# A two-layer interaction network on one core: the order of work inside a tile changed on four engines, and the first layer run two tiles ahead

## The chip, the core and the metric

One NeuronCore of one Trainium2 chip. The metric is the device time of one execution in microseconds, first to last instruction and what lies around them.

## The reference

For each sample and each of K = 32 channels, a score matrix of 40 x G products is put through a softmax over its 40 rows f, weighted by `x0_wv`, and multiplied by a weight matrix of (40 G) x 200. Layer 0 has G = 40, layer 1 has G = 200 and takes layer 0's output; the two outputs are summed over k.

```python
for wq, wk, wv, cw in params:                 # two layers
    x0_wk = inputs * wk; x0_wv = inputs * wv  # (512, 40, 32)
    xi_wq = res * wq                          # (512, G, 32)
    phi = einsum('bfk,bgk->bkfg', x0_wk, xi_wq)
    alpha = softmax(phi, axis=2)              # over f
    x = alpha * transpose(x0_wv)[..., None]
    out = einsum('bkc,cj->bjk', x.reshape(B, K, -1), cw[0])   # j = 200
    outs.append(out); res = out
return concatenate(outs, axis=1).sum(axis=-1)
```

All of it is float32; the output is 512 x 400.

## The kernel before

The 512 x 32 pairs (b, k) are cut into 128 tiles of 128 pairs (4 samples). Each of five engines has its own instruction list, written out by hand; they meet in semaphores. `tiles_of` runs an engine's `body(t, s)` for the tiles t = -6 to 3 unrolled, for 4 to 121 in a loop of two tiles per turn (`Fori`, s = t % 2), and for 122 to 129 unrolled.

In the body of tile t each engine works on several tiles at once, as the stages are staggered:

- **Layer 0, tile t + 3 to t + 5.** GpSimd: `products0` (L630), `args0` (the score products, L638, and the subtraction of the row maximum, L642), and after VectorE's sum and reciprocal `weight0` (L660, L662). VectorE: `max0` (four small operations, L715 to L723), `sum0_of` (L727), `recip0` (L733). ScalarE: `exp0` (L513). TensorE: 13 transposes (`l0_transpose`, L381, in four rounds that ScalarE copies out, L519) and 13 products with cw0 (`l0_product`, L389), then the sum over k (`l0_ksum`, L395).
- **q, tile t + 2.** Layer 0's output times wq is split into bf16 parts for layer 1 in three steps of VectorE (`q_stage` 0: L743; 1: L747, L748; 2: L751, L752) and two pairs of casts on ScalarE (`q_cast`). All operands of steps 1 and 2 lie in SBUF. SyncE stores the parts (`write_q`) and loads them in another layout (`read_q`, L225) into q_st, beside the a_diag operand (`load_a`, 16 small loads, L213).
- **Layer 1's scores, tile t.** TensorE makes 2 halves of 10 chunks (`arg_chunk`, L320), ScalarE their exponentials into E (`exps`, L508), with three PSUM banks between them.
- **Layer 1's softmax and sum, tiles t - 1 and t - 2.** TensorE: `sums` (L336, 40 matmuls for each half), VectorE: `reciprocal` (L757 to L767: the reciprocal and its split into three bf16 parts, `part_step` counts them), TensorE: four `spread` products (L347) that put the reciprocal on all partitions in the one bank psB, VectorE: four `normalise` operations (L772, E times psB), TensorE: two `ksum` (L362, L367) with v_st, which GpSimd builds (`build_v`, L621), into psZ. ScalarE's `z_copy` (L557) takes psZ to SBUF, SyncE stores it (`store_z`).

TensorE's order in a body is written out: between the chunks stand the pieces of the other stages. `spread(t - 1, 0, 0)` comes after the first two transpose rounds, `spread(t - 1, 0, 1)` after product 4, `spread(t - 1, 1, 0)` after the first ksum of the second half, `spread(t - 1, 1, 1)` at the end. Each spread waits until the normalise before it has read psB:

```python
pe.wait_ge(part_step, 4 * (t + 1))          # spread: all three parts
if pos(2 * i + p):
    pe.wait_ge(norm_done, 2 * i + p)
```

VectorE's body: `reciprocal`, `normalise` (0,0), (0,1), q step 1, `max0`, (even tiles) `a_bounds`, q step 2, `sum0_of`, `recip0`, `normalise` (1,0), (1,1), q step 0. GpSimd's body: (even) `a_rows` 0, `products0`, `build_v`, (even) `a_rows` 1, `weight0`, (even) `a_rows` 2, `args0`. SyncE's body: `load_a`, `read_q`, `store_ks`, `store_z`, `write_q`, (odd) `write_a`.

Before the tiles, SyncE loads the inputs and constants in one queue; cw0 goes to 124 partitions, cw1 to 125 in three pieces, one early and two near the end, where their space comes free. After the tiles z is loaded back 128 rows at a time (`load_z`) and multiplied by cw1 (transposes L492, products L482).

Of the kernel before, what the change touches and what calls it, by code (L numbers as in the profile page):

```python
# [5 lines left out]
B, F, K, J = 512, 40, 32, 200  # L6
# [28 lines left out]
FIRST, LOOP0, LOOP1, END = -6, 4, 122, TILES + 2  # L35
# [14 lines left out]
def cin_kernel(nc, x_rows, x_units, w_rows, wv_units, cw0, cw1, ident_d, sum_f, bcast_k, sum_k, col_mask, diag_m, out):  # L50
# [3 lines left out]
    with ExitStack() as ctx:  # L54
# [116 lines left out]

        def tiles_of(engine, body, between=None):
# [14 lines left out]
        N_CONST = 8  # L187

        @block.sync
        def _(sp):  # L190
            sp.dma_start(w_sb[:], w_rows).then_inc(loaded_w, 16)
            sp.dma_start(x_all[:, 0:X_FIRST * F], x_rows[:, 0:X_FIRST * F]).then_inc(loaded_x, 16)
            for dst, src in ((ident[:], ident_d), (ones_f[:], sum_f), (bck_f, bcast_k), (ones_k[:], sum_k),
                             (cmask[:], col_mask), (wvu[:], wv_units)):
                sp.dma_start(dst, src).then_inc(loaded, 16)
            sp.dma_start(cw0_sb[0:CH0, 0:NCH0 - 1, :], cw0[0:CH0 * (NCH0 - 1)].rearrange("(c p) j -> p c j", p=CH0)).then_inc(loaded, 16)
            sp.dma_start(cw0_sb[0:C0 - CH0 * (NCH0 - 1), NCH0 - 1, :], cw0[CH0 * (NCH0 - 1):C0]).then_inc(loaded, 16)
            sp.dma_start(x_all[:, X_FIRST * F:NX], x_rows[:, X_FIRST * F:NX]).then_inc(loaded_x_rest, 16)
# [62 lines left out]
            def load_cw1(c0, c1):  # L261
                sp.dma_start(bigf[0:CH1, c0 * J:c1 * J], cw1[:, c0 * J:c1 * J]).then_inc(loaded_cw1, 16)
# [10 lines left out]
            def between(t):  # L273
                if t == -1:
# [36 lines left out]
        def _(pe):  # L311
# [28 lines left out]
            def spread(t, h, p):  # L340
                i = 2 * t + h
                pe.wait_ge(part_step, 4 * (t + 1))
                if pos(2 * i + p):
                    pe.wait_ge(norm_done, 2 * i + p)
                for j in range(2):
                    for n in range(3):
                        mm = nc.tensor.matmul(psB[:, j * G:(j + 1) * G], bck[:, h, 2 * p + j, :], r_part[:, n, :],  # L347
                                              start=n == 0, stop=n == 2)
# [50 lines left out]
            def body(t, s):  # L399
                T = t + 3  # L400
                s_of[0] = 1 - s
                for h in range(2):
                    n = 2 * t + h
                    e = (2 * s + h) % 4

                    def chunks(*cs):
                        if live(t):
                            for c in cs:
                                arg_chunk(n, c, h, s)

                    if h == 0 and live(t):
                        group_ready(t, s)
                    chunks(0, 1)
                    if h == 0 and live(t + 2):
                        l0_ksum(t + 2)
                    chunks(2)
                    if h == 0:
                        if live(t - 1):
                            sums(t - 1, 1, (e + 3) % 4)
                        if live(t - 2):  # L420
                            ksum(t - 2, 1, s, (e + 1) % 4)
                        chunks(3, 4, 5)
                        if live(T):
                            l0_transpose(T, 0)
                            l0_transpose(T, 1)
                        if live(t - 1):
                            spread(t - 1, 0, 0)
                        chunks(6)
                        if live(T):
                            l0_transpose(T, 2)  # L430
                            l0_transpose(T, 3)
                        chunks(7)
                        if live(T):
                            l0_product(T, 0, 2)
                        chunks(8)
                        if live(T):
                            l0_product(T, 2, 4)
                        if live(t - 1):
                            spread(t - 1, 0, 1)
                        chunks(9)  # L440
                        if live(T):
                            l0_product(T, 4, 5)
                    else:
                        if live(t):
                            sums(t, 0, (e + 3) % 4)
                        if live(t - 1):
                            ksum(t - 1, 0, 1 - s, (e + 1) % 4)
                            spread(t - 1, 1, 0)
                        chunks(3, 4, 5)
                        if live(T):  # L450
                            l0_product(T, 5, 7)
                        chunks(6)
                        if live(T):
                            l0_product(T, 7, 9)
                        chunks(7)
                        if live(T):
                            l0_product(T, 9, 11)
                        chunks(8)
                        if live(T):
# [415 lines left out]
```

## Time and profile before

| | us |
|---|---|
| median of 3 runs | 2844.2 |
| lowest, highest | 2839.99, 2844.56 |
| the profiled execution, its own time | 2851.44 |
| its span, first to last instruction | 2849.5 |
| TensorE matmul busy in the span | 2702.4 (95%) |
| VectorE, ScalarE, GpSimd busy | 2107.5, 1877.5, 1899.0 |
| mean granted TensorE clock | 0.984 |

The page's busy shares are means over three stretches: a start of some 100 us, the loop, and an end of some 150 us with the products of layer 1. Times in the rows are those of the profiled execution, from the span's start. PE is TensorE's matmul, PEld its weight load, DVE is VectorE, ACT ScalarE, POOL GpSimd, SPq SyncE's queue. In a row of the timeline, neighbours of one kind are merged (x4), and the bracket is the idle time of the engine before it with what ended it.

### The profile page before, as it was taken

The numbers are of one execution on the slowest core, as the hardware profiler recorded it, in microseconds if no ns is written. First come the engines' busy times: TensorE is split into PE (matmuls) and PEld (weight loads), VectorE is DVE, ScalarE is ACT, GpSimd is POOL, SyncE is SP. The second block draws the span as 40 slices with busy tenths as digits, with TensorE's granted clock in tenths as the row PEclk, the third lists the DMA queues.
The fourth block names the chain that finished last, engine by engine and source line by source line (L and its number), as shares of the span: only waits on it lengthen the run. The fifth ranks groups of instructions, "written<-read, shape, count | busy, mean of one in ns | idle before, by whom it ended". The sixth has DMA issues, their size and how long they took to land.

```text
span 2849.5 us, 103040 instructions
## 1 busy us (share of the span) xinstructions
PE 2702.4 (95%) x34688; PEld 2206.9 (77%) x34688; DVE 2107.5 (74%) x2697; ACT 1877.5 (66%) x4353; POOL 1899.0 (67%) x1353
## 2 busy tenths in 40 slices
PE   3899999999999999999999999999999999999679
PEld 3678787878777878787787778787878787887479
DVE  4678887888777878787878778787878787876500
ACT  2677777776767676767676767676777777775322
POOL 6777777777777777777777776767676767673000
PEclk8999999999999999999999999999999999999889
DMA  5222222222222222222222222222222222223494
GB/s 155 67 57 54 54 54 55 54 54 53 56 53 54 53 55 54 57 50 57 52 59 48 60 49 60 48 61 48 61 47 61 48 61 47 60 54 85 89 168 86
DMA packets 418487, 177.96 MB, mean 62 GB/s; under 512 B 338771, under 2 KB 417683, under 8 KB 417811
## 3 DMA queue, kind: packets, MB, share of 16 engines
q1 hardware_dynamic: 418442, 177.34, 27.5%
q8 instruction: 31, 0.51, 0.1%
q14 instruction: 14, 0.11, 0.0%
HBM read 96.39 MB, written 80.77 MB: 62 GB/s over the span
## 4 chain that ended last, share of the span: by engine, by line
PE 80%; ACT 8%; issue 6%; SPq 2%; DMA 2%; DVE 1%; POOL 1%; ACTq 0%; DVEq 0%; POOLq 0%
PE psM L389 18%; PE psS L336 16%; PE psA L320 14%; PE psZ L362 12%; PE psB L347 8%; ACT E L508 5%; ACT y0T L519 3%; PE psZ L482 3%; PE psM L381 3%; PE psZ L367 3%; PE psM L395 2%; PE psM L492 1%; DMA cw_sb<-cw 1%; SPq L270 1%; SPq L213 1%
## 5 line engine op out<-in xcount | busy, mean ns | idle before, releaser
L508 ACT ACTIVATE E<-psA 128x400 f32<-128x400 f32 x2560 | 1174.2, 507 | 527.0 <-PE psA L320 513.0
L772 DVE TENSOR_TENSOR E<-E,psB 128x2000 f32<-128x2000 f32 x512 | 1138.3, 2223 | 360.9 <-PE psB L347 360.9
L320 PE MATMUL psA<-q_st,a_diag 128*128 128x200 bf16 x5120 | 746.7, 252 | 24.0 <-ACT E L508 13.6
L389 PE MATMUL psM<-cw_sb,y0T 124*128 124x200 f32 (+1 forms) x3328 | 732.9, 341 | 0.0
L660 POOL TENSOR_TENSOR arg<-arg,rec 128x1600 f32<-128x1600 f32 x128 | 368.5, 2879 | 452.3 <-DVE rec L733 452.3
L320 PEld LDWEIGHTS psA<-q_st,a_diag 128*128 128x128 bf16 x5120 | 510.2, 119 | 158.2 <-ACT E L508 65.4
L389 PEld LDWEIGHTS psM<-cw_sb,y0T 124*128 124x128 f32 (+1 forms) x3328 | 534.5, 192 | 0.3 <-ACT y0T L519 0.2
L336 PE MATMUL psS<-E,ones_f 128*32 128x200 f32 x10240 | 491.1, 337 | 0.1
L662 POOL TENSOR_TENSOR arg<-arg,s 128x1600 f32<-128x1600 f32 x128 | 467.4, 3651 | 10.0
L336 PEld LDWEIGHTS psS<-E,ones_f 128*32 128x32 f32 x10240 | 306.6, 110 | 122.2 <-issue 0.6
L362 PE MATMUL psZ<-E,v_st 128*32 128x200 f32 x8192 | 396.1, 334 | 5.0 <-DVE E L772 5.0
L642 POOL TENSOR_TENSOR arg<-arg,m 128x1600 f32<-128x1600 f32 x128 | 368.7, 2881 | 21.4 <-POOL arg L638 20.2
L347 PE MATMUL psB<-r_part,bck 128*128 128x200 bf16 x3072 | 352.2, 251 | 26.9 <-DVE E L772 11.1
L638 POOL TENSOR_TENSOR arg<-s 128x1600 f32<-128x1600 f32 x128 | 369.6, 2888 | 0.1
L347 PEld LDWEIGHTS psB<-r_part,bck 128*128 128x128 bf16 x3072 | 245.6, 98 | 128.7 <-issue 94.5
L362 PEld LDWEIGHTS psZ<-E,v_st 128*32 128x32 f32 x8192 | 266.2, 110 | 88.4 <-DVE E L772 6.6
L381 PE MATMUL psM<-ident,arg 128*124 128x128 f32 (+1 forms) x1664 | 257.1, 282 | 63.8 <-DMA cw_sb<-cw 31.3
L727 DVE TENSOR_REDUCE sum<-arg 128x40 f32<-128x1600 f32 x128 | 232.9, 1820 | 85.7 <-ACT arg L513 85.7
L519 ACT COPY y0T<-psM 124x512 f32<-124x512 f32 (+1 forms) x512 | 248.7, 521 | 64.5 <-PE psM L381 64.4
L621 POOL TENSOR_TENSOR v_st<-big,wv_mask 128x256 f32<-128x256 f32 (+1 forms) x512 | 220.9, 464 | 59.3 <-PE psZ L367 59.3
L381 PEld LDWEIGHTS psM<-ident,arg 128*124 128x124 f32 (+1 forms) x1664 | 186.8, 141 | 94.1 <-ACT y0T L519 39.0
L757 DVE RECIPROCAL psS<-psS 128x200 f32<-128x200 f32 x128 | 181.3, 1417 | 59.7 <-PE psS L336 59.7
(47 smaller groups left out, 1971.9 us busy)
## 6 DMA issues: line engine op xcount, KB each, us to landing
q_st<-q_parts SPq DMA_DIRECT2D x256, 200.0 KB, 3.6
a_diag<-a_parts SPq DMA_DIRECT2D x2048, 3.8 KB
q_parts<-q_out SPq DMA_DIRECT2D x128, 250.0 KB, 2.0
E<-z_dram SPq DMA_DIRECT2D x16, 1000.0 KB, 12.3
q_parts<-q_out SPq DMA_DIRECT2D x128, 100.0 KB, 2.0
z_dram<-zS SPq DMA_DIRECT2D x512, 25.0 KB, 1.6
z_dram<-zS SPq DMA_DIRECT2D x512, 12.5 KB, 1.4
q_parts<-q_out SPq DMA_DIRECT2D x128, 50.0 KB, 1.8
```

The lines of the kernel that those rows point to most:

```text
L320: mm = nc.tensor.matmul(psA[:, bank, j * G:(j + 1) * G], a_diag[:, s, u, :, fa], q_st[:, s, u, :], start=True, stop=True)
L336: mm = nc.tensor.matmul(psS[32 * ul:32 * ul + 32, 0:G], ones_f[:, h], E[:, e, fa, ul * G:(ul + 1) * G], start=h == 0 and fa == 0, stop=h = ...
L347: mm = nc.tensor.matmul(psB[:, j * G:(j + 1) * G], bck[:, h, 2 * p + j, :], r_part[:, n, :], start=n == 0, stop=n == 2)
L362: nc.tensor.matmul(psZ[32 * fa:32 * fa + 32, a * G:(a + 1) * G], v_st[:, s, unit(h, ul), fa, :], E[:, e, fa, ul * G:(ul + 1) * G], start=h ...
L381: mm = nc.tensor.transpose(psM[0:n, bank, (c - lo) * P:(c - lo + 1) * P], arg0[:, s_of[0], c * CH0:c * CH0 + n], ident[:])
L389: mm = nc.tensor.matmul(psM[:, 0, 0:J], y0T[0:n, c, :], cw0_sb[0:n, c, :], start=i == 0, stop=i == NCH0 - 1)
L508: nc.scalar.activation(E[:, e, c // 2, (c % 2) * 2 * G:(c % 2 + 1) * 2 * G], psA[:, ARG_BANK[c], 0:2 * G], ACT.Exp).then_inc(exp_done, 1)
L638: nc.gpsimd.tensor_tensor(a3, s0[:, s, 0].unsqueeze(2).to_broadcast((P, F, F)), s0[:, s, 1].unsqueeze(1).to_broadcast((P, F, F)), ALU.mult ...
L642: nc.gpsimd.tensor_tensor(a3, a3, m0[:].unsqueeze(2).to_broadcast((P, F, F)), ALU.subtract).then_inc(arg0_done, 1)
L660: nc.gpsimd.tensor_tensor(a3, a3, rec0[:].unsqueeze(2).to_broadcast((P, F, F)), ALU.mult).then_inc(norm0_done, 1)
L662: nc.gpsimd.tensor_tensor(a3, a3, s0[:, s, 2].unsqueeze(1).to_broadcast((P, F, F)), ALU.mult).then_inc(y0_done, 1)
L772: v.tensor_tensor(x, x, psB[:, 0:2 * G].unsqueeze(1).to_broadcast((P, FA, 2 * G)), ALU.mult).then_inc(norm_done, 1)
```

## The change

- **TensorE.** `body` is cut into `head` (up to product 8, behind chunk 6 of the second half) and `rest`; the loop runs `rest(t)`, `head(t + 1)`, so that its jump stands between chunks 6 and 7 of a second half and no longer between two tiles. The order of the pieces is the same. A tile's first spread waits for the parts of the reciprocal one by one, with the parts as its outer loop.
- **VectorE.** q steps 1 and 2 stand before `normalise` (0,0) and (0,1), and `z_copy` comes from ScalarE to behind `normalise` (0,1).
- **ScalarE.** The second pair of q casts takes `z_copy`'s place in the first half; `exp0` stands right behind the second half's first three exps.
- **SyncE.** `store_ks` and `write_q`, for tile t + 1, come between `load_a` and `read_q` of the same tile; the x rows beyond the first 8 tiles are loaded after body 0.
- **Layer 0** runs two tiles ahead of layer 1 instead of three: its index is one lower on every engine (T = t + 2), and the bodies begin at t = -5.
- **Loads.** cw0 and cw1 are padded to 128 rows on the host, cw0 is loaded second of the constants.

```diff
-FIRST, LOOP0, LOOP1, END = -6, 4, 122, TILES + 2
+FIRST, LOOP0, LOOP1, END = -5, 4, 122, TILES + 2
...
+            with engine.Fori(LOOP0 // 2, LOOP1 // 2) as pair:
+                for s in range(2):
+                    rest(pair * 2 + s, s)
+                    head(pair * 2 + s + 1, 1 - s)
...
-            for dst, src in ((ident[:], ident_d), (ones_f[:], sum_f), (bck_f, bcast_k), (ones_k[:], sum_k),
-                             (cmask[:], col_mask), (wvu[:], wv_units)):
+            for dst, src in ((ident[:], ident_d), (cw0_sb[:], cw0), (ones_k[:], sum_k), (ones_f[:], sum_f),
+                             (cmask[:], col_mask), (wvu[:], wv_units), (bck_f, bcast_k)):
...
                     load_a(t + 1, 1 - s)
+                    store_ks(t + 1)
+                    write_q(t + 1, 1 - s)
                     read_q(t + 1, 1 - s)
-                if live(t + 2):
-                    store_ks(t + 2)
...
-                if live(t + 2):
-                    write_q(t + 2, s)
...
-                sp.dma_start(bigf[0:CH1, c0 * J:c1 * J], cw1[:, c0 * J:c1 * J]).then_inc(loaded_cw1, 16)
+                sp.dma_start(bigf[:, c0 * J:c1 * J], cw1[:, c0 * J:c1 * J]).then_inc(loaded_cw1, 16)
...
-                pe.wait_ge(part_step, 4 * (t + 1))
                 if pos(2 * i + p):
                     pe.wait_ge(norm_done, 2 * i + p)
-                for j in range(2):
-                    for n in range(3):
+                for n in range(3):
+                    if h == 0 and p == 0:
+                        pe.wait_ge(part_step, 4 * t + (1, 3, 4)[n])
+                    for j in range(2):
...
-                        if live(t + 2):
-                            ks_copy(t + 2)
-                            q_cast(t + 2, s, 0)
+                        if live(t + 1):
+                            ks_copy(t + 1)
+                            q_cast(t + 1, 1 - s, 0)
...
-                        if live(t - 2):
-                            z_copy(t - 2, s)
+                        if live(t + 1):
+                            q_cast(t + 1, 1 - s, 1)
...
-                        if live(t + 2):
-                            q_cast(t + 2, s, 1)
-                        if live(t + 4):
-                            exp0(t + 4, s)
+                        if live(t + 3):
+                            exp0(t + 3, 1 - s)
...
                 if r:
                     reciprocal(t - 1)
+                if live(t + 1):
+                    q_stage(t + 1, 1 - s, 1)
+                if r:
                     normalise(t - 1, 0, 0, 2 * (1 - s))
+                if live(t + 1):
+                    q_stage(t + 1, 1 - s, 2)
+                if r:
                     normalise(t - 1, 0, 1, 2 * (1 - s))
-                if live(t + 2):
-                    q_stage(t + 2, s, 1)
-                if live(t + 5):
-                    max0(t + 5, 1 - s)
+                if live(t - 2):
+                    z_copy(t - 2, s)
+                if live(t + 4):
+                    max0(t + 4, s)
...
-                if live(t + 2):
-                    q_stage(t + 2, s, 2)
-                if live(t + 4):
-                    sum0_of(t + 4, s)
-                    recip0(t + 4)
+                if live(t + 3):
+                    sum0_of(t + 3, 1 - s)
+                    recip0(t + 3)
```

## Rows read from the trace of the kernel before

**Rows 1.** Window: us, busy us (instructions) of PE, PEld, DVE, ACT, POOL; clock, DMA share, GB/s.
```profile
1000.00:1400.00 400.00, 393.90 (x5214) 319.76 (x5216) 319.66 (x414) 283.45 (x661) 290.17 (x208) 1.00 0.24 55
```

**Rows 2.** Timeline, an odd tile: start us, duration us, engine, line, [idle before <-releaser].
```profile
1401.20 1.42 DVE L757 RECIPROCAL psS<-psS 128x200 f32<-128x200 f32 x1 [0.27 <-PE psS L336]
...
1402.74 0.37 DVE L761 CAST r_part<-psS 128x200 bf16<-128x200 f32 x1
...
1403.95 0.37 DVE L767 TENSOR_TENSOR r_part<-psS,r_part 128x200 bf16<-128x200 f32 x1
...
1405.17 2.24 DVE L772 TENSOR_TENSOR E<-E,psB 128x2000 f32<-128x2000 f32 x1 [0.85 <-PE psB L347]
...
1407.73 0.68 PE L347 MATMUL psB<-r_part,bck 128*128 128x200 bf16 x6
...
1408.45 2.24 DVE L772 TENSOR_TENSOR E<-E,psB 128x2000 f32<-128x2000 f32 x1 [1.03 <-PE psB L347]
...
1408.62 1.91 ACT L508 ACTIVATE E<-psA 128x400 f32<-128x400 f32 x4 [0.50 <-PE psA L320]
1408.77 1.73 POOL L621 TENSOR_TENSOR v_st<-big,wv_mask 128x256 f32<-128x256 f32 x4
...
1410.60 0.42 DVE L747 SCALAR_TENSOR_TENSOR qf<-qf,amn 128x200 f32<-128x200 f32 x1
...
1411.20 1.31 PEld L362 LDWEIGHTS psZ<-E,v_st 128*32 128x32 f32 x32
...
1411.86 1.55 ACT L513 ACTIVATE arg<-arg 128x1600 f32<-128x1600 f32 x1
...
1413.44 1.82 DVE L727 TENSOR_REDUCE sum<-arg 128x40 f32<-128x1600 f32 x1 [0.81 <-ACT arg L513]
```

**Rows 3.** Timeline, the end of that tile and the next one's start.
```profile
1415.78 2.88 POOL L660 TENSOR_TENSOR arg<-arg,rec 128x1600 f32<-128x1600 f32 x1 [5.29 <-DVE rec L733]
...
1417.85 0.46 PEld L347 LDWEIGHTS psB<-r_part,bck 128*128 128x128 bf16 x6 [0.17 <-DVE E L772]
...
1418.68 0.33 PEld L320 LDWEIGHTS psA<-q_st,a_diag 128*128 128x128 bf16 x4 [0.38 <-ACT E L508]
...
1421.66 1.42 DVE L757 RECIPROCAL psS<-psS 128x200 f32<-128x200 f32 x1 [0.57 <-PE psS L336]
...
1422.34 2.88 POOL L638 TENSOR_TENSOR arg<-s 128x1600 f32<-128x1600 f32 x1
...
1425.39 2.88 POOL L642 TENSOR_TENSOR arg<-arg,m 128x1600 f32<-128x1600 f32 x1 [0.17 <-POOL arg L638]
```

**Rows 4.** Timeline of the prologue: GpSimd and VectorE side by side.
```profile
58.15 2.17 DVE L747 SCALAR_TENSOR_TENSOR qf<-qf,amn 128x200 f32<-128x200 f32 x1 [0.79 <-ACT qf L540]
60.17 3.56 POOL L662 TENSOR_TENSOR arg<-arg,s 128x1600 f32<-128x1600 f32 x1
60.24 3.71 DVE L748 TENSOR_TENSOR qf<-qf,q_out 128x200 f32<-128x200 f32 x1
```

**Rows 5.** Timeline and one window of the start (columns as rows 1 and 2).
```profile
3.75 0.43 POOL L630 TENSOR_TENSOR s<-big,w_sb 128x120 f32<-128x120 f32 x1 [3.30 <-DMA big<-x_rows]
...
31.33 2.25 PE L381 MATMUL psM<-ident,arg 128*124 128x128 f32 x9 [31.33 <-DMA cw_sb<-cw]
...
83.97 1.97 PE L381 MATMUL psM<-ident,arg 128*124 128x128 f32 x8 [8.64 <-POOL arg L662]
...
35.00:40.00 5.00, 4.88 (x27) 4.57 (x26) 2.22 (x2) 2.26 (x4) 0.33 (x1) 1.00 1.09 387
```

**Rows 6.** Timeline of the last tiles.
```profile
2618.77 0.54 PE L320 MATMUL psA<-q_st,a_diag 128*128 128x200 bf16 x4 [2.84 <-DMA q_st<-q_parts]
2619.83 3.46 PE L336 MATMUL psS<-E,ones_f 128*32 128x200 f32 x40
...
2682.22 0.49 ACT L557 COPY zS<-psZ 128x400 f32<-128x400 f32 x1 [4.27 <-PE psZ L367]
...
2687.02 2.24 DVE L772 TENSOR_TENSOR E<-E,psB 128x2000 f32<-128x2000 f32 x1 [0.86 <-PE psB L347]
```

More of the change, by code:

```diff
@@ L397, in _ @@
             s_of = [0]
[L399 to L419, printed above, removed]
-                        if live(t - 2):
[L421 to L459, printed above, removed]
-                            l0_product(T, 11, NCH0)
-                        chunks(9)
-                        if live(t - 1):
-                            spread(t - 1, 1, 1)
@@ new lines, in chunks, with head @@
+            def chunks(t, s, h, *cs):
+                if live(t):
+                    for c in cs:
+                        arg_chunk(2 * t + h, c, h, s)
+            def head(t, s):
+                T = t + 2
+                s_of[0] = s
+                if live(t):
+                    group_ready(t, s)
+                chunks(t, s, 0, 0, 1)
+                if live(t + 1):
+                    l0_ksum(t + 1)
+                chunks(t, s, 0, 2)
+                if live(t - 1):
+                    sums(t - 1, 1, (2 * s + 3) % 4)
+                if live(t - 2):
+                    ksum(t - 2, 1, s, (2 * s + 1) % 4)
+                chunks(t, s, 0, 3, 4, 5)
+                if live(T):
+                    l0_transpose(T, 0)
+                    l0_transpose(T, 1)
+                if live(t - 1):
+                    spread(t - 1, 0, 0)
+                chunks(t, s, 0, 6)
+                if live(T):
+                    l0_transpose(T, 2)
+                    l0_transpose(T, 3)
+                chunks(t, s, 0, 7)
+                if live(T):
+                    l0_product(T, 0, 2)
+                chunks(t, s, 0, 8)
+                if live(T):
+                    l0_product(T, 2, 4)
+                if live(t - 1):
+                    spread(t - 1, 0, 1)
+                chunks(t, s, 0, 9)
+                if live(T):
+                    l0_product(T, 4, 5)
+                chunks(t, s, 1, 0, 1, 2)
+                if live(t):
+                    sums(t, 0, 2 * s)
+                if live(t - 1):
+                    ksum(t - 1, 0, 1 - s, (2 * s + 2) % 4)
+                    spread(t - 1, 1, 0)
+                chunks(t, s, 1, 3, 4, 5)
+                if live(T):
+                    l0_product(T, 5, 7)
+                chunks(t, s, 1, 6)
+                if live(T):
+                    l0_product(T, 7, 9)
@@ L465, in between, with rest @@
+            def rest(t, s):
+                T = t + 2
+                chunks(t, s, 1, 7)
+                if live(T):
+                    l0_product(T, 9, 11)
+                chunks(t, s, 1, 8)
+                if live(T):
+                    l0_product(T, 11, NCH0)
+                chunks(t, s, 1, 9)
+                if live(t - 1):
+                    spread(t - 1, 1, 1)
             def between(t):
@@ L469, in between @@
                     pe.wait_ge(bck_ready, 1)
-            tiles_of(pe, body, between)
+            turned_tiles_of(pe, head, rest, between)
             zb = E[:].rearrange("p (n s) a g -> p n (s a g)", n=2)
             pe.wait_ge(loaded_cw1, 48)
+            pe.wait_ge(z_copied, TILES)
             for n in range(B // P):
@@ L550, in a_casts @@
                 nc.scalar.copy(a_part[:, n], a_row[:]).then_inc(a_cast, 1)
[L552 to L557 removed]
             def body(t, s):
[L560 removed]
+                T = t + 2
                 for h in range(2):
```

69 lines of the change are left out of this document (43 added, 26 removed).

## The prediction

> **What bounds the kernel now.** I read the windows of the whole run first: between 1000 and 1400 us TensorE is busy 393.9 of 400 us at full granted clock, VectorE 319.7, ScalarE 283.5, GpSimd 290.2 [rows 1]. TensorE sets the pace, at some 20.3 us for one of the 128 tiles: two of VectorE's reciprocals open two neighbouring tiles 20.46 us apart [rows 2, 3]. The other engines have 5 to 7 us of slack per tile, but the slack lies in certain places, and what counts is who stands on whom there. So I read one tile in the timeline, as a frame whose zero is VectorE's reciprocal (1401.20 for an odd tile, 1421.66 for the even one behind it).
>
> In the odd frame VectorE ends its last part of the reciprocal at 3.12 (1403.95 + 0.37), idles 0.85, runs normalise (0,0) from 3.97 to 6.21, idles 1.03 for the second spread, and runs normalise (0,1) from 7.25 [rows 2]. The change puts the q operations into these two holes. They are holes of VectorE, not of GpSimd: GpSimd multiplies by the reciprocal from 1415.78, and behind it, with no wait of note, come the argument product (1422.34) and the subtraction of the maximum (1425.39 to 1428.27). In the next frame, counted from 1421.66, the last two stand at 0.68 and at 3.73 to 6.61 [rows 3]. GpSimd is free where the q operations stand today, at 1410.60: its v_st work ended at 1410.50 [rows 2].
>
> That matters because of the prologue. An L748 that began at 60.24 took 3.71 us beside GpSimd's L662 (60.17 to 63.73) and ended 0.22 after it; an L747 at 58.15 took 2.17 [rows 4]; alone L747 takes 0.42 [rows 2]. The operations with two SBUF inputs are the ones that stood still; the normalise, with one input in PSUM, keeps its 2.24 us beside GpSimd [rows 2, 3]. The Trainium skill (page "SBUF — State Buffer", section "Who interferes with whom") says the same, that a VectorE instruction with two SBUF inputs and a GpSimd instruction that reads SBUF exclude each other for a whole instruction, the first issued going first; the trace agrees.
>
> **The change, part by part, in the loop.**
>
> (a) *Start of GpSimd's chain.* With q's second step gone, exp0 on ScalarE follows the four exps at once: 1408.62 + 1.91, less the 0.09 by which neighbours overlap, is 1410.44 (normalise (0,1) ends 1410.69, L747 starts 1410.60); it ends 1411.99 instead of 1413.41 [rows 2]. VectorE is there in time: from 1410.60 to 1412.63 it now does q and the small max, and in place of q's four operations it does one copy. The row sum thus starts 1.42 us earlier, and GpSimd's multiplication at 14.58 - 1.42 = 13.16 of the frame.
>
> (b) *TensorE's own gains.* The last spread waits 0.17 for normalise (1,0) [rows 3]; that comes 1.4 us earlier, so the wait goes, worth some 0.13 of matmul time. At the loop's end, TensorE's next weights come 0.38 late [rows 3]; this is charged to ScalarE, but only the pair boundary has it. The turned loop puts the jump behind four long f32 products; I take 0.33 per pair as saved, bounds 0 and 0.38. The Trainium skill ("Runtime: NRT & Kernel Launch", section "Instruction fetch mechanics") says that a taken branch outside the fetched window must wait for its target; by it the turn saves nothing and the sum would be 19 us higher. No row here shows it at another place. The spread by parts gains TensorE nothing: it comes before a transpose that waits for ScalarE's copies anyway.
>
> (c) *The copy of z.* It leaves ScalarE, where nobody waits for it, for VectorE, behind normalise (0,1). No row has this copy there. A 200 wide PSUM operation takes 0.37, a 2000 wide one 2.24 [rows 2], so 400 take 0.57 (bounds 0.50 and 0.65). Normalise ends its turn at 1410.60, the copy ends 1411.17, and TensorE's ksum of the tile before wanted to load at 1411.20: with 0.03 to 0.06 of signalling (the row sum starts 0.03 behind exp0) it loses about 0.04 per tile (0 to 0.15), 5 us in all.
>
> (d) *q's first step at 3.04.* The even frame: the odd tile's length is now 20.46 - 0.13 - 0.33 + 0.04 = 20.04. The subtraction L642 follows the multiplication by 1425.39 - 1415.78 = 9.61, so it starts at 13.16 + 9.61 - 20.04 = 2.73 and runs to 5.61. L747 is issued at 3.04, 0.3 us too late. It ends 5.83; L748 then stands behind a small GpSimd product (a_rows; an estimate of 0.35, from L630's 0.43 for 120 columns [rows 5]) and ends at 6.4. Normalise (0,0) starts at 6.35 instead of 3.97, and TensorE's second spread, which had come 0.1 us after it, waits 2.3 us for the only psB bank. Everything of the frame moves by that, exp0 and GpSimd too. In the odd frame GpSimd has one more operation (0.35) before its arguments: the multiplication at 15.54 of a frame of 22.3, so L642 is ready at 15.54 + 9.96 - 22.34 = 3.16. L747 (3.04) goes first, L642 second, L748 (3.38) waits until 6.3: 2.4 us. The margins are 0.3 and 0.2 us. If L638 ended later than 3.04, both q operations would slip in ahead of L642.
>
> About 123 frames have both: 123 x 2.35 = 289 us. This price is bounded below by 0 and above by 123 x 2.9 (a whole L642).
>
> (e) *q's second step* and its casts on ScalarE: in a stalled frame behind GpSimd's short work, free. In an unstalled one they meet the v_st products (1.73 long [rows 2]); two waits of up to 0.65 push normalise (0,1) by some 0.65.
>
> (f) *SyncE.* write_q now stands between load_a and read_q, with the wait for q's last step and for the store in the queue; store_z and write_a are behind it. q ends at 7.2 of an unstalled frame and 9.3 of a stalled one; issue, store, issue and load take an estimated 8 us, so q_st is there at 15.2 or 17.3, and the next tile wants it at 17.0 or 19.3 (1418.68 less the jump's wait [rows 3]). Nothing, with 1.8 us to spare.
>
> **Start.** Today the first transposes wait for cw0 until 31.33 and body 0's, the fourth set, run at 83.97 [rows 5]. Bulk loads on 128 rows ran at 387 GB/s [rows 5], so cw0 is there by some 15 us and GpSimd decides: x at 3.75, a_rows first (3 us), arguments 5.95, exp 1.55, sum to multiplication 2.34, weights 6.56 [rows 2, 3] give 23; two further sets at that chain's 16.4 give 56 for body 0, whose set is now the third. Saved 27 us (15 to 30, since q's path to the first q_st is nearly as long).
>
> **Tail.** A bulk load on 125 rows delays q_st, and TensorE waits 2.84, after which 40 matmuls take 3.46 [rows 6]; that is the lower clock level, and up to half of it, 1.7, is lost: -4.5. Against it, z's last but one copy was made by ScalarE at 2682.22 and now follows a normalise that began 2687.02 [rows 6]: 6.6 later, and the final loads with it. The last weight load no longer sits in their way; I let the two cancel (-5 to +7).
>
> **TensorE's clock.** After the idle 2.84 us it ran at the lower level (1.2 GHz) for the 40 matmuls, up to 1.7 lost [rows 6]. A stall of 2.3 per tile may do that in none or in all of 123 frames, 0 to 209 us. The one row is for a longer gap, so I take a quarter, 52 us.
>
> **Sum.** 289 - 16 (wait, 123 x 0.13) - 19 (jump, 59 x 0.33) + 5 - 27 - 4.5 + 52 = +280. The profiled execution took 2851.4 us, 7 above the median of 2844.2; against that median the forecast is 2844 + 280, rounded down to 3120 us.
>
> **Rivals.**
> *Only every other frame stalls* (the 0.2 margin fails): 62 x 2.3 + 61 x 0.65 = 182, with half the clock term, 26, less 61 for all the gains and the copy: 2990 us. For it: the margin. Against: the order of issue, as far as rows 4 tell.
> *The q operations slip through, only the second step meets v_st*: 123 x 0.65 = 80 - 61 = +19, about 2860 us. Needs GpSimd 0.5 us later in every frame.
> *No exclusion in the loop, the holes are filled for nothing*: 2844 - 61, some 2783 us, faster. It happens if L642 begins after 3.6 of the frame, where today's phase (3.73) would put it; that is what speaks for it. Against: part (a) moves it forward by 1.4.
> *The change doesn't do what it says* (the jump costs as much in its new place): +19 on any of these.
>
> **How the numbers follow.** Both frames 0.50; every other frame 0.19; slipping through 0.10; no exclusion 0.17; the clock low in nearly every frame, above 3260, 0.04. The likeliest case alone has 2990 to 3260. The range 2845 to 3260 leaves out the no-exclusion case, the lower edge of the third and the last. A measurement here tells 0.2%, some 6 us, from no change. Faster: 0.17 + 0.03 = 0.20; same 0.03; slower 0.77.
>
> **What would show it.** Right: L747 or L748 with a mean of 2 to 3 us in the groups, VectorE's wait for them nowhere named, TensorE's idle time before L347 at the second spread 2 us per tile, "released by" the normalise; exp0 straight behind the exps. The first transposes near 23 us, body 0's near 57. Wrong: L747 and L748 near 0.42 and 0.36, a tile of 20.05 us, and L642 starting beyond 3.6 of the frame.

## The result and the profile after

| | us |
|---|---|
| before, median of 4 runs | 2844.4 |
| after, median of 4 runs (lowest, highest) | 3076.5 (3074.65, 3080.67) |
| ratio, 95% interval | 1.0819 (1.080 to 1.0838) |
| the profiled execution after, its span | 3072.8 |

The changed kernel is 8.2% slower. Its page has one row that did not stand among the costly ones before. L752 is the first instruction of q step 1 (L747 before), L753 the second, L777 the normalise, L361 the spread.

```profile
PE 2764.1 (90%) x34688; PEld 2229.5 (73%) x34688; DVE 2435.2 (79%) x2825; ACT 1821.5 (59%) x4225; POOL 1925.9 (63%) x1353
...
PE 61%; DVE 23%; issue 11%; ACT 2%; POOL 1%; DVEq 1%; DMA 1%; SPq 1%; ACTq 0%; POOLq 0%
...
L361 PE MATMUL psB<-r_part,bck 128*128 128x200 bf16 x3072 | 354.7, 252 | 213.2 <-DVE E L777 211.7
...
L752 DVE SCALAR_TENSOR_TENSOR qf<-qf,amn 128x200 f32<-128x200 f32 x128 | 308.6, 2411 | 6.8 <-ACT qf L553 5.4
```

A 200 wide operation that takes 0.42 us alone [rows 2] now has a mean of 2.41, 128 times. VectorE's busy time counts it as work, so its higher share is no work. TensorE, which had 393.9 of 400 us, has this (columns as in [rows 1]; the granted clock is the third from the right):

```profile
1000.00:1400.00 400.00, 365.05 (x4749) 292.80 (x4748) 339.45 (x392) 248.88 (x581) 268.48 (x189) 0.98 0.22 49
```

The timeline of two neighbouring tiles, which answers to [rows 2, 3]:

```profile
1398.67 1.42 DVE L762 RECIPROCAL psS<-psS 128x200 f32<-128x200 f32 x1 [0.39 <-PE psS L349]
...
1400.43 2.88 POOL L646 TENSOR_TENSOR arg<-arg,m 128x1600 f32<-128x1600 f32 x1 [0.17 <-POOL arg L642]
...
1401.81 1.73 DVE L752 SCALAR_TENSOR_TENSOR qf<-qf,amn 128x200 f32<-128x200 f32 x1
...
1403.90 2.23 DVE L777 TENSOR_TENSOR E<-E,psB 128x2000 f32<-128x2000 f32 x1
...
1406.18 0.69 PE L361 MATMUL psB<-r_part,bck 128*128 128x200 bf16 x6 [0.83 <-DVE E L777]
...
1413.08 2.88 POOL L665 TENSOR_TENSOR arg<-arg,rec 128x1600 f32<-128x1600 f32 x1 [1.92 <-DVE rec L738]
...
1419.80 1.42 DVE L762 RECIPROCAL psS<-psS 128x200 f32<-128x200 f32 x1 [0.39 <-PE psS L349]
...
1422.99 2.88 POOL L646 TENSOR_TENSOR arg<-arg,m 128x1600 f32<-128x1600 f32 x1 [0.17 <-POOL arg L642]
...
1423.01 3.07 DVE L752 SCALAR_TENSOR_TENSOR qf<-qf,amn 128x200 f32<-128x200 f32 x1
1426.01 0.60 DVE L753 TENSOR_TENSOR qf<-qf,q_out 128x200 f32<-128x200 f32 x1
1426.53 2.22 DVE L777 TENSOR_TENSOR E<-E,psB 128x2000 f32<-128x2000 f32 x1
...
1428.82 1.18 PE L361 MATMUL psB<-r_part,bck 128*128 128x200 bf16 x6 [2.33 <-DVE E L777]
```

In both frames L752 ends some 0.2 us behind GpSimd's subtraction L646 (1403.54 against 1403.31, 1426.08 against 1425.87). In the second frame GpSimd is ahead by 0.02 us, and VectorE stands for the whole of it; in the first it is ahead by 1.4, and only the rest is lost. The normalise follows, and TensorE's second spread follows that. One of two neighbouring tiles is of the one kind, the next of the other; 20 tiles from 1398.67 on take 447.83 us, 22.39 each. Frames of the kind that begins at 1419.80 are alike through the whole loop: L646 starts 3.15 to 3.20 us behind the reciprocal, and TensorE waits 2.30 to 2.35. Frames of the other kind are not: L646 starts at 0.94 to 2.61, L752 lasts 0.90 to 2.56, and TensorE waits between nothing and 1.67 us, 0.97 in the mean of 59 frames.

Behind the wait of 0.83 the second spread takes 0.69 us, behind the wait of 2.33 it takes 1.18. The windows of those stretches show why, again in the third column from the right:

```profile
1406.20:1408.00 1.80, 1.74 (x16) 1.44 (x16) 1.57 (x3) 0.81 (x2) 0.00 (x0) 1.00 0.24 91
...
1428.80:1431.00 2.20, 2.18 (x11) 1.89 (x12) 1.48 (x3) 0.50 (x1) 0.00 (x0) 0.50 0.35 128
1431.00:1434.00 3.00, 3.00 (x55) 2.08 (x56) 2.40 (x6) 2.51 (x4) 0.00 (x0) 0.81 0.28 66
1434.00:1440.00 6.00, 6.00 (x75) 5.13 (x68) 4.32 (x3) 2.94 (x7) 3.34 (x2) 1.00 0.47 100
```

A granted clock of 0.50 is the lower level, 1.2 GHz of 2.4. After this longer idle time TensorE has it for 2.20 us and, by the mean of 0.81, for some 1.1 of the next 3.00; it does there in 3.3 us what takes 1.7 at the full clock.

The clock does not fall behind every such wait, and what it takes is mostly given back. Here are two pairs of tiles, each tile from its reciprocal to the next one:

```profile
1510.09:1532.71 22.62, 20.09 (x273) 16.24 (x269) 19.35 (x22) 13.88 (x33) 15.14 (x11) 1.00 0.22 51
1532.71:1554.67 21.96, 20.09 (x273) 16.25 (x269) 19.06 (x24) 14.01 (x34) 14.91 (x12) 1.00 0.21 48
1554.67:1578.91 24.24, 21.70 (x273) 16.84 (x269) 19.50 (x21) 13.90 (x33) 16.73 (x11) 0.93 0.21 48
1578.91:1599.24 20.33, 20.08 (x273) 16.24 (x269) 17.44 (x23) 13.90 (x34) 13.29 (x12) 1.00 0.23 51
...
1541.04 0.69 PE L361 MATMUL psB<-r_part,bck 128*128 128x200 bf16 x6 [1.65 <-DVE E L777]
```

Both pairs open with a wait of 2.31 us. In the first the clock stays at 1.00, and the next tile waits 1.65. In the second it falls, the same 273 matmuls are busy 1.61 us longer, and the next tile has no wait at all: L646 starts 25.20 us behind the pair's first reciprocal in either pair (1535.29 and 1579.87), so that it stands at 2.58 of the next frame in the one and at 0.96 in the other. Either pair takes 44.6 us. In the loop the clock falls in 35 of 59 pairs. The 24 others all take 44.6 us, the 35 take 44.5 to 45.7, 44.9 in the mean. What decides whether it falls, no run here shows.

The waits of TensorE between 400 and 2400 us, where before there had been one group of 8.4 us (psA for ScalarE's exponentials), columns us in total, times, longest:

```profile
PE psB L361 <- DVE E L777: 146.3, 83, 2.3
PE psM L395 <- ACT y0T L532: 15.0, 89, 0.2
```

Start and end, against [rows 5, 6]:

```profile
23.26 2.23 PE L395 MATMUL psM<-ident,arg 128*124 128x128 f32 x9 [23.26 <-POOL arg L667]
...
56.74 1.91 PE L395 MATMUL psM<-ident,arg 128*124 128x128 f32 x8
...
2909.25 1.41 DVE L762 RECIPROCAL psS<-psS 128x200 f32<-128x200 f32 x1
...
2917.89 0.57 DVE L783 COPY zS<-psZ 128x400 f32<-128x400 f32 x1
...
2918.60 2.90 PE L376 MATMUL psZ<-E,v_st 128*32 128x200 f32 x32 [2.91 <-DVE zS L783]
```

Body 0's transposes come at 56.74 instead of 83.97, 27.2 us earlier. From the last tile's reciprocal to the end it is 3072.8 - 2909.25 = 163.6 us; before it was 2849.5 - 2680.1 = 169.4. The wait for q_st at 2618 is gone; with the slow matmuls behind it that is some 4.4 us. The spans differ by 3072.8 - 2849.5 = 223.3 us; so the loop lost 223.3 + 27.2 + 5.8 + 4.4 = 261 us, and the ends gave 37 back.

### The profile page after: what moved, and what is told of

It is laid out like the page before. It is cut to its first block, busy times and chain, and to the rows that moved or that the text cites. A ratio compares the mean times of both kernels' runs of the same rounds, so it can differ in the third digit from the quotient of the medians.

```text
span 3072.8 us, 103128 instructions
## 1 busy us (share of the span) xinstructions
PE 2764.1 (90%) x34688; PEld 2229.5 (73%) x34688; DVE 2435.2 (79%) x2825; ACT 1821.5 (59%) x4225; POOL 1925.9 (63%) x1353
## 4 chain that ended last, share of the span: by engine, by line
PE 61%; DVE 23%; issue 11%; ACT 2%; POOL 1%; DVEq 1%; DMA 1%; SPq 1%; ACTq 0%; POOLq 0%
PE psS L349 17%; PE psM L403 12%; PE psA L333 12%; DVE E L777 9%; PE psB L361 8%; PE psZ L376 6%; DVE psS L762 6%; PE psZ L495 3%; DVE qf L753 2%; ACT E L521 2%; DVE psS L768 2%; PE psM L409 2%; DVE r_part L770 2%; DVE r_part L766 2%; PE psZ L381 1%
## 5 line engine op out<-in xcount | busy, mean ns | idle before, releaser
L777 DVE TENSOR_TENSOR E<-E,psB 128x2000 f32<-128x2000 f32 x512 | 1138.7, 2224 | 333.5 <-PE psB L361 333.3
L333 PE MATMUL psA<-q_st,a_diag 128*128 128x200 bf16 x5120 | 777.3, 257 | 15.3 <-DMA q_st<-q_parts 4.6
L333 PEld LDWEIGHTS psA<-q_st,a_diag 128*128 128x128 bf16 x5120 | 521.7, 120 | 155.1 <-ACT E L521 58.0
L361 PE MATMUL psB<-r_part,bck 128*128 128x200 bf16 x3072 | 354.7, 252 | 213.2 <-DVE E L777 211.7
L349 PE MATMUL psS<-E,ones_f 128*32 128x200 f32 x10240 | 525.0, 353 | 0.1
L361 PEld LDWEIGHTS psB<-r_part,bck 128*128 128x128 bf16 x3072 | 252.8, 98 | 299.1 <-DVE E L777 251.2
L349 PEld LDWEIGHTS psS<-E,ones_f 128*32 128x32 f32 x10240 | 320.7, 116 | 148.5 <-issue 11.4
L376 PE MATMUL psZ<-E,v_st 128*32 128x200 f32 x8192 | 395.7, 334 | 5.6 <-DVE zS L783 2.9
L646 POOL TENSOR_TENSOR arg<-arg,m 128x1600 f32<-128x1600 f32 x128 | 368.6, 2879 | 21.0 <-POOL arg L642 20.2
L376 PEld LDWEIGHTS psZ<-E,v_st 128*32 128x32 f32 x8192 | 259.7, 110 | 95.0 <-DVE E L777 6.7
L752 DVE SCALAR_TENSOR_TENSOR qf<-qf,amn 128x200 f32<-128x200 f32 x128 | 308.6, 2411 | 6.8 <-ACT qf L553 5.4
L395 PE MATMUL psM<-ident,arg 128*124 128x128 f32 (+1 forms) x1664 | 261.3, 284 | 52.0 <-POOL arg L667 30.4
L532 ACT COPY y0T<-psM 124x512 f32<-124x512 f32 (+1 forms) x512 | 254.4, 532 | 44.6 <-PE psM L395 44.6
L395 PEld LDWEIGHTS psM<-ident,arg 128*124 128x124 f32 (+1 forms) x1664 | 185.7, 140 | 99.2 <-ACT y0T L532 68.3
L625 POOL TENSOR_TENSOR v_st<-big,wv_mask 128x256 f32<-128x256 f32 (+1 forms) x512 | 227.3, 472 | 37.9 <-PE psZ L381 37.9
```

The lines of the kernel that those rows point to most:

```text
L333: mm = nc.tensor.matmul(psA[:, bank, j * G:(j + 1) * G], a_diag[:, s, u, :, fa], q_st[:, s, u, :], start=True, stop=True)
L349: mm = nc.tensor.matmul(psS[32 * ul:32 * ul + 32, 0:G], ones_f[:, h], E[:, e, fa, ul * G:(ul + 1) * G], start=h == 0 and fa == 0, stop=h = ...
L376: nc.tensor.matmul(psZ[32 * fa:32 * fa + 32, a * G:(a + 1) * G], v_st[:, s, unit(h, ul), fa, :], E[:, e, fa, ul * G:(ul + 1) * G], start=h ...
L395: mm = nc.tensor.transpose(psM[0:n, bank, (c - lo) * P:(c - lo + 1) * P], arg0[:, s_of[0], c * CH0:c * CH0 + n], ident[:])
L646: nc.gpsimd.tensor_tensor(a3, a3, m0[:].unsqueeze(2).to_broadcast((P, F, F)), ALU.subtract).then_inc(arg0_done, 1)
L777: v.tensor_tensor(x, x, psB[:, 0:2 * G].unsqueeze(1).to_broadcast((P, FA, 2 * G)), ALU.mult).then_inc(norm_done, 1)
```

## The experiments

Eleven kernels ran, all built on the changed one; the kernel before had medians of 2847.8, 2848.1 and 2845.3 us beside the three groups of them. Where two of them are compared, it is medians of 4 or 5 runs.

**1. q_psum and q1_psum: one SBUF operand less.** In q_psum:

```diff
-v.scalar_tensor_tensor(out=m, in0=q, scalar=amn[..], in1=m, ...)
-v.tensor_tensor(r, q, q_out[:, s, 2, :], ALU.subtract)
+v.scalar_tensor_tensor(out=m, in0=q, scalar=amn[..], in1=psZ[:, 0:G], ...)
+v.tensor_tensor(r, psZ[:, 0:G], q_out[:, s, 2, :], ALU.subtract)
 # step 2 likewise: m and r replaced by psZ[:, 0:G]
```

> Changes the computation: from the third tile on, the three instructions of q step 1 and step 2 that take two operands from SBUF take one of them from psZ (PSUM) instead, so the parts of q hold other numbers; shapes, order and count of the instructions stay. Theory (VectorE's q step 1 with two SBUF operands and GpSimd's subtraction shut each other out): the 128 instructions of L752, 2.41 us each in the changed kernel, fall to about 0.65, the wait of the spread for the first normalise (211.7 us) falls to some 20 us, a frame falls from 22.39 to about 20.1, the whole to 2775 to 2800 us. Rival (order alone: the first normalise is late because it stands behind q step 1, or something else than GpSimd holds L752): L752 stays above 1.5 us and the whole stays within 30 us of 3076.

> As the kernel that takes psZ in both steps, but only q step 1 does so here (it changes the numbers of q's parts); step 2 keeps its two SBUF operands. Theory: step 1 takes no stall, frames are near 20.1 to 20.8, and GpSimd's work then begins to meet q step 2 (its first instruction's mean rises from about 0.6 to between 0.6 and 1.3 us): 2775 to 2860 us. Rival 1 (slipping through costs nothing: step 2 never meets a GpSimd instruction): the same time as with both steps in PSUM within 10 us. Rival 2 (the loss has another cause than the two SBUF operands of step 1): within 30 us of 3076.

In both, the parts of q that layer 1 works on hold other numbers than the computation asks for; only the time counts here.

Measured: q_psum 2800.0 us, at the upper edge of its range, ratio to before 0.9836 (0.982 to 0.9851); q1_psum 2820.6 us, 0.9906 (0.9891 to 0.9921). The theory holds, the rival (order alone) falls: the instructions and their order are the same (one wait more, for psZ, is long fulfilled), and 276 us are gone. q_psum has its own control, as its first three tiles still use SBUF. The groups of L757 (q step 1's first instruction in this kernel), busy and mean ns:

```profile
L757 DVE SCALAR_TENSOR_TENSOR qf<-qf,amn,psZ 128x200 f32<-128x200 f32 x125 | 52.8, 422 | 12.5
...
L757 DVE SCALAR_TENSOR_TENSOR qf<-qf,amn 128x200 f32<-128x200 f32 x3 | 6.8, 2265 | 4.8 <-ACT qf L553 4.8
```

and its timeline where the two engines start 0.01 us apart:

```profile
1049.66 2.88 POOL L646 TENSOR_TENSOR arg<-arg,m 128x1600 f32<-128x1600 f32 x1 [0.17 <-POOL arg L642]
1049.67 0.42 DVE L757 SCALAR_TENSOR_TENSOR qf<-qf,amn,psZ 128x200 f32<-128x200 f32 x1
```

That is the pair of 1422.99 and 1423.01 above with 0.42 in place of 3.07. By the Trainium skill (page "SBUF — State Buffer", section "Who interferes with whom") a VectorE instruction with at most one SBUF input, outside the modes that use both port pairs, does not contend with GpSimd; these rows agree.

In q1_psum step 2 still has two SBUF operands, and it does meet the v_st products: its first instruction has a mean of 0.56 us instead of 0.37, and the kernel is 20.6 us slower; a tile takes 20.28 us instead of 20.14. Experiment 3 shows by which way such a delay reaches TensorE.

**2. pool_waits and pool_unturned: GpSimd steps aside.** The computation stays, and the one that costs 2.88 lets the short ones go first:

```diff
 # GpSimd, args0(T), ahead of the subtraction L646
 pool.wait_ge(max_step, 2 * T + 2)
+if pos(T - 5):
+    pool.wait_ge(q_steps, Q_STEPS * (T - 2) + 3)
```

> Same computation as the changed kernel, with one wait more: GpSimd's subtraction of the layer 0 arguments waits until both instructions of q step 1 are done. Theory (exclusion): q step 1 finds GpSimd idle in every frame, L752 falls from 2.41 to some 0.6 us, GpSimd starts its subtraction 1 to 3 us later and has the room for it (it is busy 1926 of 3073 us), frames are near 20.2, the whole is 2780 to 2815 us, below the kernel before (2844) by 1 to 2.3%. Rival 1 (GpSimd now becomes late: its later subtraction meets q step 2 or delays exp0 and the weights): L756 or the wait of sum0 for exp0 grows, 2850 to 2950 us. Rival 2 (no exclusion; the order costs): within 30 us of 3076.

> As the kernel in which GpSimd's subtraction waits for q step 1, with TensorE's loop not turned: the body is head and rest of one tile again, so that the jump back stands between the last products of a pair and the next head, as in the kernel before. By the row of the kernel before, 0.33 us of PE idle at a jump that is not hidden, 63 jumps: 15 to 22 us slower than the turned kernel, so about 2800 to 2830 us. [...]

Measured: pool_waits 2823.9 us, 0.9918 (0.9905 to 0.9932); pool_unturned 2825.3, 0.992 (0.9906 to 0.9933). pool_waits missed its range by 9 us, though it beats both kernels: q step 1 is at 0.49 and 0.43 us, and a tile takes 20.32 us, not 20.2. Its timeline has the rest:

```profile
1002.12 0.53 DVE L758 TENSOR_TENSOR q_out<-qf,q_out 128x200 bf16<-128x200 f32 x1 [0.50 <-ACT q_out L557]
...
1003.01 2.22 DVE L779 TENSOR_TENSOR E<-E,psB 128x2000 f32<-128x2000 f32 x1
...
1004.06 1.90 PE L349 MATMUL psS<-E,ones_f 128*32 128x200 f32 x40
...
1005.16 0.56 DVE L785 COPY zS<-psZ 128x400 f32<-128x400 f32 x1
...
1005.87 1.56 PE L376 MATMUL psZ<-E,v_st 128*32 128x200 f32 x32
```

In a tile's other half the products L376 begin 1.72 behind the first of the sums L349; in this half it is 1.81 (in the next tile 1.96), right behind the z copy, which stands behind the normalise, which stands behind q step 2 and its 0.50 of idling for ScalarE's casts. A stall of TensorE of this size is easily overlooked: between 400 and 2400 us the profile names no releaser for it, only "issue" on the weight load (us in total, times, longest):

```profile
PEld psZ L376 <- issue: 33.4, 98, 0.4
```
The turned and the unturned loop are equal here, but a wait for VectorE could have swallowed a jump; so both went again without that wait.

**3. early_z, its two variants, and z_on_act.**

```diff
 # VectorE
+z_copy(t - 2, s)
 q_stage(t + 1, 1 - s, 2)
 normalise(t - 1, 0, 1, 2 * (1 - s))
-z_copy(t - 2, s)
```

early_z_unturned has `head(t, s); rest(t, s)` as one body, early_z_spread the one wait for all parts ahead of the first spread; z_on_act has ScalarE copy z behind its second cast of q.

> Same computation as the changed kernel. GpSimd's subtraction waits for q step 1, and VectorE's z copy (0.57 us) stands ahead of q step 2, in the place where VectorE idles 0.43 to 0.50 us for ScalarE's casts (L758 [0.50 <-ACT q_out L557]). Theory (what remains of 0.25 us a tile between the kernel with only the wait, 20.39 us a tile, and the kernel with q from PSUM, 20.15, is that TensorE's products with v_st wait for the z copy, which ends at 1005.72 where L376 begins at 1005.87): L376 starts right behind the sums in every frame, a tile is 20.15 us, the whole 2793 to 2802 us. Rival (those products wait for the second normalise, not for the copy): L376 still begins 0.1 to 0.3 us late, within 6 us of 2824.

> As the kernel with the early z copy, TensorE's loop not turned. Theory A (the jump back costs TensorE 0.33 us a pair unless a wait behind it hides it; with the turned and unturned kernels equal before, 2824 and 2825, it was hidden by the wait for the z copy): 15 to 22 us above the turned kernel. Theory B (the jump back is free in either place in this kernel): within 4 us of the turned kernel.

> As the kernel with the early z copy, but the first spread of a tile waits for all parts of the reciprocal at once, as before the change. Theory: the parts end later than TensorE comes to the spread by 0.13 us a tile (as in the kernel before): 12 to 20 us above the kernel with the spread by parts. Rival (TensorE comes to the spread later than all parts are there, since the reciprocal starts 0.4 us behind the sums in any case): within 4 us.

> GpSimd's subtraction waits for q step 1; the z copy is ScalarE's again, behind the second cast of q in the first half of a tile. Theory: VectorE has no copy and TensorE's products wait for none, but ScalarE's exponentials come later by the copy, 0.04 us a tile at TensorE as in the kernel before (psA waits for E there, 8.4 us in 2000): 2798 to 2806 us. Rival 1 (ScalarE is late enough to hold TensorE more): 2810 to 2850. Rival 2 (the copy's place made no difference): within 4 us of 2824.

Measured: early_z 2798.1 us, 0.9826 (0.9813 to 0.984); early_z_unturned 2796.9, 0.982 (0.9807 to 0.9834); early_z_spread 2807.0, 0.9855 (0.984 to 0.987); z_on_act 2795.2, 0.9815 (0.9801 to 0.9828).

The copy of z, not the normalise, held the products: 25.8 us for one instruction moved by three places (0.18 us a tile, and 3 us at the end). In early_z the copy is done long before the sums, and L376 begins 1.72 behind them in this half too:

```profile
1013.75 0.56 DVE L785 COPY zS<-psZ 128x400 f32<-128x400 f32 x1
...
1016.21 1.90 PE L349 MATMUL psS<-E,ones_f 128*32 128x200 f32 x40
...
1017.93 1.54 PE L376 MATMUL psZ<-E,v_st 128*32 128x200 f32 x32
```

The "issue" row for L376 is gone. q1_psum has such a row as well (21.6 us, 49 times), and q_psum has none: there q step 2's meeting with the v_st products held TensorE through the z copy. In early_z step 2 is as long as in q1_psum (0.56 us) and costs nothing.

The turned loop gives nothing: without it the kernel is 1.2 us faster, within the noise, and a tile takes 20.14 us in both, where the theory of the jump wanted 15 to 22 us more. The spread by parts is worth 8.9 us, less than the 12 to 20 expected. z_on_act came out 3 us better than early_z, and not slower as expected; its windows in the loop are the same, and its end is 3 us shorter (from the last reciprocal 157.1 us against 160.3), so ScalarE's copy costs TensorE nothing in the loop.

**4. rows_124 and cw0_last: the loads.** Both on z_on_act. rows_124 loads cw0 and cw1 into 124 and 125 partitions (`cw0_sb[0:CH0]`, `bigf[0:CH1, ...]`) from the same padded arrays; cw0_last moves cw0 to the end of the list of constants.

> As the kernel with the waiting GpSimd and the z copy on ScalarE, but cw0 and cw1 are loaded into 124 and 125 partitions again, cw0 still second of the constants. Theory A (the 128 partitions spread the load over more DMA engines, which is what took away the wait for q_st near the end, 2.84 us and up to 1.7 of clock, and shortens the last loads by up to 7 us): the first transposes stay at 23.3 us if cw0 is there in time, the wait for q_st near the end comes back, and the whole is 3 to 12 us above 2795. Theory B (two tiles ahead and the new queue order did that, not the rows): within 2 us of 2795, with no wait for q_st.

> As the kernel with the waiting GpSimd and the z copy on ScalarE, but cw0, in its 128 rows, is the last of the constants instead of the second. Theory A (GpSimd's chain decides the start, and the bulk load on 128 rows is fast enough in any place): the first transposes stay within 1 us of 23.3 and the whole within 2 us of 2795. Theory B (the place in the queue decides): the first transposes wait for the load, at 24 to 31 us, and the whole is 1 to 8 us longer; how much of such a delay reaches the end shows whether GpSimd's third set of weights (body 0's transposes at 56.7 us) has slack.

Measured: rows_124 2827.6 us, 0.9941 (0.9927 to 0.9954); cw0_last 2794.5, 0.9821 (0.9807 to 0.9834). With 128 rows the place in the queue is worth nothing (the first transposes come at 23.26 in cw0_last). The padding to 128 partitions, four rows for cw0 and three for cw1, is worth 32 us, of which the expectation saw 12 at most. Windows of z_on_act, the last column GB/s:

```profile
5.00:10.00 5.00, 0.00 (x0) 0.00 (x0) 0.60 (x4) 0.52 (x2) 3.69 (x4) 1.00 1.00 360
10.00:15.00 5.00, 0.00 (x0) 0.00 (x0) 1.44 (x5) 1.54 (x1) 3.08 (x2) 1.00 1.07 370
```

and of rows_124:

```profile
5.00:10.00 5.00, 0.00 (x0) 0.00 (x0) 0.62 (x4) 0.52 (x2) 3.68 (x4) 1.00 0.89 177
10.00:15.00 5.00, 0.00 (x0) 0.00 (x0) 1.44 (x5) 1.54 (x1) 3.09 (x2) 1.00 1.10 198
```

SyncE's queue is held too. First its issue of x_units in z_on_act, then its timeline in rows_124 with two waits of that kernel's TensorE, at the start and near the end:

```profile
5.89 4.61 SPq L215 DMA_DIRECT2D big<-x_units  x1
...
5.95 24.42 SPq L215 DMA_DIRECT2D big<-x_units  x1
30.41 2.43 SPq L221 DMA_DIRECT2D a_parts<-a_part  x3
...
30.16 2.25 PE L395 MATMUL psM<-ident,arg 128*124 128x128 f32 x9 [30.16 <-DMA big<-bcast_k]
...
2596.51 0.86 PE L333 MATMUL psA<-q_st,a_diag 128*128 128x200 bf16 x4 [9.74 <-DMA q_st<-q_parts]
```

The issue of x_units takes 24.42 us instead of 4.61, and the first store of the loop's chain waits for it. The first transposes, expected at 23.3, wait for the last constant until 30.16; the fourth set of layer 0 transposes is at 88.0 instead of 76.6, 11.4 us. Another 9.7 us are the wait for q_st, and the stretch from the last reciprocal is 8 us longer (165.1 against 157.1); the remaining 3 lie between. The Trainium skill (page "DMA: Bandwidth & Descriptors", section "Why a DMA increments its semaphore by 16 and not by 1") says that a transfer is spread over the largest number of engines up to 16 that divides the outer size on both sides; that makes 4 for 124, 5 for 125 and 16 for 128. The halved rate goes that way; how many engines each load used, no trace here shows.

**5. transpose_apart: TensorE's last regular wait.** On z_on_act, whose loop still had L395 wait 0.17 us in each tile for ScalarE's copy of the transposes, a wait that the kernel before did not have. In z_on_act between 400 and 2400 us:

```profile
PE psM L395 <- ACT y0T L532: 16.6, 99, 0.2
```

The change:

```diff
 # TensorE (ScalarE's copies likewise)
 chunks(6); l0_transpose(T, 2)
-l0_transpose(T, 3)
 chunks(7)
-l0_product(T, 0, 2)
+l0_transpose(T, 3)
 chunks(8)
-l0_product(T, 2, 4)
+l0_product(T, 0, 4)
```

> As the kernel with the waiting GpSimd and the z copy on ScalarE, but the fourth round of layer 0 transposes stands one chunk later on TensorE (behind chunk 7), its copy on ScalarE behind chunk 7's exponentials, and the first four products go together behind chunk 8. Theory (TensorE's last regular wait, 0.17 us a tile for ScalarE's y0T copy, L395 [0.17 <-ACT y0T L532], is removed): 20.15 falls to about 19.98 us a tile, 2772 to 2785 us. Rival (ScalarE's later copy delays the products or the exponentials that feed psA, so that TensorE waits there instead): 2793 us or more.

Measured: 2769.9 us, 0.9733 (0.972 to 0.9747), the fastest here, 2 us below the expected range. The window in the middle:

```profile
1000.00:1400.00 400.00, 398.84 (x5322) 327.88 (x5314) 336.46 (x423) 283.15 (x671) 302.20 (x211) 1.00 0.25 55
```

TensorE is now busy 398.8 of 400 us, and between 400 and 2400 us none of its matmuls waits for another engine. Taking away a wait of 0.17 gave 25.3 us, 0.20 a tile. Where the other 0.03 come from is not shown; the change also joins four products that had stood apart.

## Why the prediction came out as it did

The side, the cause and most of the size were right: 3120 us forecast, 3076.5 measured. The likeliest case, both frames stall, is what the trace shows of VectorE; at TensorE only one kind of frame has the whole wait in every tile. The steps:

- **(d), q step 1 against the subtraction.** The mechanism is shown by experiment 1, down to its condition, two SBUF operands. The size failed: the step gave both frames 2.3 to 2.4 us. One kind has that: L646 was forecast at 3.16 of the frame and came at 3.19, the wait of TensorE is 2.33. It took L752, though, not the instruction behind it: q step 1 is issued at 3.2, not 3.04, and the margin of 0.2 us was gone. In the other kind L646 was forecast at 2.73. Where the clock held it came at 2.56 to 2.61, near the forecast, the normalise starts at 6.05 and not at 6.35, and TensorE waits 1.65. Where the clock had fallen in the tile before, it came at 0.94 to 2.44, with a wait of nothing to 1.50. The wait for the normalise is 211.7 us over the run, 199 more than in q_psum, which has 12.4 of it; forecast 289.
- **The clock term.** Forecast 52 us (0 to 209), as a quarter of 123 losses of 1.7 us. The loss has that size, 1.68 us by the granted clock of 0.93 over a tile, and the 35 of them in the loop make 59 us; the frames with the shorter waits have none. The busy time of TensorE is 78.7 us longer than in q_psum for the same 34688 matmuls (2764.1 against 2685.4), of that 35 us in the sums L349 alone, mean 353 ns instead of 336; what makes up the other 20 us, some of it outside the loop, is open. But the forecast added this term to the stalls, and there it was wrong: the pairs whose clock falls take 44.9 us in the mean against 44.6, so that the clock costs some 12 us on balance (35 x 0.33), and the rest of its loss comes off the next tile's wait. The stalls alone, by the pairs at full clock, are 22.3 us a tile against 20.14 in q_psum.
- **(b), TensorE's own gains.** Forecast 35 us: 16 for a wait, 19 for the jump. early_z has 20.14 us a tile against 20.30 before, 20 us over 123 tiles. The term that failed is the jump: 0 instead of 0.33 a pair. The 0.38 at the loop's end in [rows 3] was charged to ScalarE by the profile; as the kernel with the jump back in its old place is no slower, it was not the jump. The Trainium skill (page "Runtime: NRT & Kernel Launch", section "Instruction fetch mechanics") says that a taken branch whose target is not in the fetched window must wait for its target; the prediction took from it that the turn saves nothing, and the measured 0 is on that side. Whether TensorE waits for its instructions at the jump in either place, no run shows. "The spread by parts gains TensorE nothing" failed too: 8.9 us, which leaves 11 for the wait. A new wait of 0.17 a tile at the transposes L395 was not forecast; experiment 5 takes it away.
- **(c), the z copy.** Its duration was right (0.568 against 0.57). Its price, 0.04 us a tile, was for a frame in which the normalise ends at its old place; behind q step 2 it does not. The changed kernel shows no such wait at L376 in the loop, where the stall of (d) stands ahead of it; with the stall gone it was 0.18 us a tile, 25.8 us in all with the end. That is a general trap: the forecast priced this step in the old frame, not in the frame that the other moved steps make.
- **(e), (f).** Step 2 meets v_st where frames are not stalled, 0.14 us a tile by q1_psum, within the 0.65 given, and by the row of experiment 3 only through the z copy. No q_st wait came up in the loop, as forecast.
- **Start and tail.** 27.2 us against 27; 10.2 against 4.5. rows_124 shows that part of this hangs on the 128 partitions, and cw0_last that none of it hangs on the place in the queue. Of the 27, some 11 go with the rows; that the rest comes from two tiles ahead instead of three was not tried alone. The tail's term was too small as the two parts that were to cancel did not: the z copy cost 2.9 us, the lighter loads gave more (8 us in rows_124).

The sum redone with what was measured: 200 (waits) + 79 (busy time) - 20 - 27 - 10 = 222, against 223.3 between the spans. It adds up what TensorE lost, and is no list of independent causes, as the first two terms trade places from pair to pair. Against the forecast of +280 the errors are -89 in (d), +27 in the clock, +10 in the gains with the z copy, -6 at the ends. Of the 57 us between 280 and 223 the medians show 44, since the profiled execution before lay 7 us above its median, the one after 2 below, and the forecast was rounded down by 4. The rivals: "every other frame" (2990) describes the whole-length stalls, but the other frames lost 0.97 us in the mean at TensorE as well, and the measured time lies between that rival and the forecast; "no exclusion in the loop", 2783 us, is near what the same order gives when the exclusion is taken away (2800).

## What to carry to other kernels

A hole of VectorE is only free if GpSimd's timetable is read over it as well: before an operation with two SBUF operands is moved, look at what GpSimd runs there in every parity of the loop, and let one operand come from PSUM, or let GpSimd wait for the short operation. Price a moved step in the frame that all the moves together make, not in the old one, and suspect an "issue" gap ahead of a weight load of being a wait for the operation that ended just before it. Load constants into 128 partitions even if the last ones are padding. And do not add a loss of TensorE's clock to a stall that another engine sets: look whether the next wait gives it back.

## What was not expected of the hardware

- Who comes first decides even at 0.02 us: GpSimd's 2.88 us instruction at 1422.99 held a 0.42 us one of VectorE issued at 1423.01 for 3.07 us, and with one operand in PSUM the same pair overlapped freely (1049.66, 1049.67).
- A 124 partition load beside others brought the 16 engines' traffic down to 177 and 198 GB/s from 360 and 370, at a DMA share near 1 in both cases (0.89 and 1.10 against 1.00 and 1.07), and SyncE's queue was held for 24.42 us at the issue of another transfer, against 4.61.
- Taking away a wait of 0.17 us a tile on TensorE gave 0.20 us a tile; waits of 2.30 to 2.35 us were followed by some 3.3 us at the lower clock level in 35 tiles of the loop and by none in 24, the waits of up to 1.67 us between them by none.
- The 1.68 us that the lower clock took from a tile lengthened a pair of tiles by 0.3 in the mean: the next wait for GpSimd's and VectorE's chain was shorter by the rest.
